# Transposed inputs and transposed layer-0 scores in a two-layer graph attention kernel

## What was changed

The host lays out x, adj and the weights transposed and in the order of the partitions; x comes twice, transposed (`xT_in`) and natural. GpSimd splits xT into its high and low part, from SBUF. Layer 0's scores are computed with keys on the partitions, so that the exponentials, masked by the transposed adj, can go into the product with v0 as they are: the transposition of p0 is gone from TensorE. The value product has two more columns (258): one holds the key bias of each row, and in the second product a column of ones gives the row sums, whose reciprocal is taken when the product is read. For this, v0 and a0 take two banks (`twin`) that g, k, x1T and r share. The lists of the engines are in another order.

```diff
 TENSOR_ORDER = """
 transpose:0
 scores:0 v1
 scores:1 transpose:1 g
 scores:2 x1T transpose:2 attend_last r
 scores:3 q
-scores:4 transpose:3 s0
-scores:5 k transpose:4 v0 transpose:5
-scores:6 y p0T
-scores:7 transpose:6 transpose:7 xT attend_first a0
+scores:4 transpose:3 v0
+scores:5 s0 transpose:4 k transpose:5
+scores:6 y
+scores:7 transpose:6 transpose:7 attend_first a0
 """
 SCALAR_ORDER = """
...
 exp:2 q copy:2 r copy:3
-exp:3 oT p0 k copy:4 v0
-exp:4 copy:5
-exp:5 p0T xT copy:6
+exp:3 oT v0 copy:4 p0
+exp:4 k copy:5
+exp:5 p0T copy:6
 exp:6 copy:7
 exp:7
 """
 VECTOR_ORDER = """
...
-mask:2 rows copy:1
+mask:2 copy:1
 mask:3 q oT copy:2 copy:3
-mask:4 p0m copy:4 k
-mask:5 copy:5 v0 copy:6
+mask:4 rows v0 copy:4
+mask:5 p0m copy:5 k copy:6
 mask:6 h1 p0T stats1
-mask:7 copy:7 xT h0
+mask:7 copy:7 h0
 """
 GPSIMD_ORDER = """
...
-neg:3
+neg:3 xT_hi
 neg:4 oT_lo
-neg:5
+neg:5 xT_lo
...
-        v1_ps, r_ps, k_ps, p0T_ps = [work[0]] * 4
-        g_ps, q_ps, v0_ps, xT_ps = [work[1]] * 4
-        x1T_ps, s0_ps, y_ps, a0_ps = [work[2]] * 4
+        work2 = bank("work2")
+        twin = ctx.enter_context(nc.psum_tensor("twin", [P, 2, 512], F32))
+        work0, work1 = (twin[:, i, :].rearrange("p (a n) -> p a n", a=2) for i in range(2))
+        g_ps, k_ps = work0, work0
+        x1T_ps, r_ps = work1, work1
+        v1_ps, q_ps, s0_ps, y_ps = [work2] * 4
+        v0_ps, a0_ps = twin, twin
...
+                def coming_xT_hi():
+                    pool.wait_ge(xT_landed[coming.parity], coming.count_of_parity())
+                    if (coming + (-2)).started:
+                        pool.wait_ge(s0_full, (coming + (-2)).count())
+                    pool.nop(nofuse=True)
+                    nc.gpsimd.tensor_copy(xT_hi[coming.parity][:], xT_in[coming.parity][:]).then_inc(xT_hi_done, 1)
...
                 def front_v0():
-                    wait_setup(pe, front, "wv0")
-                    pe.wait_ge(xT_lo_done, front.count())
-                    if mid.started:
-                        pe.wait_ge(q_lo_done, mid.count(C))
+                    wait_split(pe, front, "wv0")
+                    wait_once(pe, front, biases_done)
+                    pe.wait_ge(g_lo_done, front.count(C))
+                    if tail.started:
+                        pe.wait_ge(r_done, tail.count())
...
                 def mid_k():
-                    wait_setup(pe, mid, "wk1")
-                    if tail.started:
-                        pe.wait_ge(r_done, tail.count())
+                    wait_split(pe, mid, "wk1")
+                    pe.wait_ge(x1T_lo_done, mid.count())
+                    if front.valid:
+                        pe.wait_ge(row_bias_done, front.count())
+                        pe.wait_ge(v0_lo_done, front.count())
...
-                def front_p0T():
-                    if mid.started:
-                        pe.wait_ge(k_lo_done, mid.count(C))
-                    transposes(p0T_ps, p0m, lambda c: pe.wait_ge(p0m_done, front.count(C, c + 1))).then_inc(p0T_full, 1)
...
                 def front_mask():
-                    dve.wait_ge(adjf_landed[front.parity], front.count_of_parity())
-                    for c in range(C):
-                        dve.wait_ge(p0_done, front.count(C, c + 1))
-                        nc.vector.tensor_tensor_reduce(p0m[:, c, :], p0[:, c, :], adj_front[front.parity][:, c, :], 1.0, 0.0,
-                                                       ALU.mult, ALU.add, sum0[:, c:c + 1]).then_inc(p0m_done, 1)
-                    dve.wait_ge(p0m_done, front.count(C))
-                    nc.vector.reciprocal(rsum0[:], sum0[:]).then_inc(rsum0_done, 1)
+                    dve.wait_ge(pair_landed[front.parity], front.count_of_parity())
+                    dve.wait_ge(p0_done, front.count(C))
+                    nc.vector.tensor_tensor(p0m[:], p0[:], adjT_front[front.parity][:], ALU.mult).then_inc(p0m_done, 1)
...
                 def front_h0():
                     dve.wait_ge(x_plus_done, front.count())
-                    dve.wait_ge(rsum0_done, front.count())
+                    dve.wait_ge(a0_full, front.count())
+                    nc.vector.reciprocal(rsum0[:].unsqueeze(2), a0_ps[:, :, D:D + 1]).then_inc(rsum0_done, 1)
                     if mid.started:
                         dve.wait_ge(x1_done, mid.count(C))
-                    residual(front, h0, a0_ps, rsum0, x_plus, a0_full, h0_done)
+                    dve.wait_ge(rsum0_done, front.count())
+                    residual(front, h0, a0_ps[:, :, 0:D], rsum0, x_plus, a0_full, h0_done)
```

More of the change, by code:

```diff
@@ L96 @@
 """
-SETUP = ("m0", "biases", "wv0", "wq1", "wk1", "wv1", "wo1", "out_bias")
-SPLIT = tuple(name for name in SETUP if name not in ("biases", "out_bias"))
+SPLIT = ("wv0", "wq1", "wk1", "wv1", "wo1")
 TENSOR_FILL = {
-    -3: "xT setup:m0 setup:biases",
-    -2: "g setup:wv0 s0 v0 setup:wq1 p0T xT a0",
-    -1: "g setup:wk1 x1T setup:wv1 setup:wo1 q s0 k v0 setup:out_bias p0T xT a0",
+    -3: "setup:m0 setup:biases",
+    -2: "g v0 s0 a0",
+    -1: "g v0 x1T q s0 k setup:out_bias a0",
 }
 SCALAR_FILL = {
-    -3: "xT setup:m0",
-    -2: "g setup:wv0 p0 v0 p0T setup:wq1 xT",
-    -1: "g setup:wk1 x1T setup:wv1 q setup:wo1 p0 k v0 p0T xT",
+    -3: "setup:wv0 setup:m0",
+    -2: "g v0 setup:wq1 p0 setup:wk1 p0T",
+    -1: "g v0 x1T q p0 k setup:wv1 p0T setup:wo1",
 }
 VECTOR_FILL = {
-    -3: "xT setup:m0 setup:biases",
-    -2: "g setup:wv0 rows p0m v0 p0T setup:wq1 xT h0",
-    -1: "stats0 norm0 g setup:wk1 x1T rows setup:wv1 q setup:wo1 p0m k v0 p0T setup:out_bias xT h0",
-}
+    -3: "setup:m0 setup:biases",
+    -2: "g rows v0 p0m p0T h0",
+    -1: "stats0 g norm0 rows v0 x1T q p0m k p0T setup:out_bias h0",
+}
+GPSIMD_FILL = {
+    -3: "xT_hi xT_lo setup:wv0",
+    -2: "x_plus xT_hi xT_lo setup:wq1 setup:wk1",
+    -1: "rstd0 xT_hi xT_lo x_plus setup:wv1 setup:wo1",
+}
+AUG = D + 2
 class Graph:
@@ L164, in sem @@
             return ctx.enter_context(nc.semaphore(name))
[L167 to L171, removed]
+        folded = sb("folded", [2, C, D])
+        wq0_sb, wk0_sb = folded[:, 0], folded[:, 1]
+        wv0_sb = sb("wv0_sb", [C, D])
@@ L172, in build @@
+        layer1_sb = sb("layer1_sb", [4, C, D])
+        plain = {"wv0": wv0_sb, "wq1": layer1_sb[:, 0], "wk1": layer1_sb[:, 1], "wv1": layer1_sb[:, 2], "wo1": layer1_sb[:, 3]}
+        wide = lambda n: AUG if n == "wv0" else D
+        w_hi = {n: sb(n + "_hi", [C, wide(n)], F32R) for n in ("m0", *SPLIT)}
+        w_lo = {n: sb(n + "_lo", [C, wide(n)], F32R) for n in ("m0", *SPLIT)}
         ident = sb("ident", [P])
-        bq0_col, bk0_col, bq1_col, bk1_col, bv1_col = (sb(n, [C]) for n in ("bq0_col", "bk0_col", "bq1_col", "bk1_col", "bv1_col"))
@@ L174, in build @@
-        bv0_row, bo1_row = sb("bv0_row", [D]), sb("bo1_row", [D])
+        cols = sb("cols", [5, C])
+        bq0_col, bk0_col, bq1_col, bk1_col, bv1_col = (cols[:, i] for i in range(5))
+        rows = sb("rows", [2, D])
+        bv0_row, bo1_row = rows[:, 0], rows[:, 1]
         out_bias = sb("out_bias", [D])
         g_bias = sb("g_bias", [C])
-        key_row = sb("key_row", [D])
         key_const = sb("key_const", [1])
         minus_half = sb("minus_half", [C])
-        x_sb = [sb(f"x{i}", [C, D]) for i in range(2)]
@@ L183, in build @@
-        adj_front = [sb(f"adj_front{i}", [C, N]) for i in range(2)]
+        xT_in = [sb(f"xT_in{i}", [C, N]) for i in range(2)]
+        pair_in = [sb(f"pair_in{i}", [2, C, N]) for i in range(2)]
+        adjT_front = [pair_in[i][:, 0] for i in range(2)]
+        x_sb = [pair_in[i][:, 1] for i in range(2)]
         x_plus = sb("x_plus", [C, D])
-        xT_hi, xT_lo = sb("xT_hi", [C, N], F32R), sb("xT_lo", [C, N], F32R)
+        xT_hi = [sb(f"xT_hi{i}", [C, N], F32R) for i in range(2)]
+        xT_lo = [sb(f"xT_lo{i}", [C, N], F32R) for i in range(2)]
@@ L233, in build @@
         oT_ps = bank("oT_ps")
-        work = [bank(f"work{i}") for i in range(3)]
-        v1_ps, r_ps, k_ps, p0T_ps = [work[0]] * 4
-        g_ps, q_ps, v0_ps, xT_ps = [work[1]] * 4
-        x1T_ps, s0_ps, y_ps, a0_ps = [work[2]] * 4
-        x_landed, adjf_landed, adjh_landed = ([sem(f"{n}{i}") for i in range(2)] for n in ("x_landed", "adjf_landed", "adjh_landed"))
+        work2 = bank("work2")
[5 more added lines that the diff above has]
+        v0_ps, a0_ps = twin, twin
+        xT_landed, pair_landed, adjh_landed = ([sem(f"{n}{i}") for i in range(2)] for n in ("xT_landed", "pair_landed", "adjh_landed"))
         stacked = [[sem(f"stacked{i}_{r}") for r in range(PER_GROUP)] for i in range(2)]
         out_stored = [sem(f"out_stored{i}") for i in range(2)]
-        folded_landed, bias0_landed, value_landed, qk_landed, layer1_landed = (
-            sem(n + "_landed") for n in ("folded", "bias0", "value", "qk", "layer1"))
+        folded_landed, cols_landed, rows_landed, value_landed, layer1_landed = (
+            sem(n + "_landed") for n in ("folded", "cols", "rows", "value", "layer1"))
```

(139 more changed lines are left out.)

210 lines of the change are left out of this document (103 added, 107 removed).

## The program it belongs to

```python
def layer0(x, adj):                      # one head of 256
    q, k, v = x @ Wq.T + bq, x @ Wk.T + bk, x @ Wv.T + bv
    w = adj * exp(q @ k.T)
    return (w / w.sum(-1, keepdims=True)) @ v

def layer1(x, adj):                      # 8 heads of 32
    s = heads(q(x)) @ heads(k(x)).T * 32 ** -0.5 * (adj + adj)
    return merge(softmax(s) @ heads(v(x))) @ Wo.T + bo

x = layernorm(x + layer0(x, adj))
x = layernorm(x + layer1(x, adj))
```

## The kernel as it stood

| | |
|---|---|
| median of 3 runs | 751.64 us |
| profiled execution, its span | 753.6 us |
| TensorE (PE) busy | 703.3 us (93%) |
| weight loads (PEld) busy | 635.2 us (84%) |
| VectorE (DVE) busy | 645.7 us (86%) |
| ScalarE (ACT) busy | 563.9 us (75%) |
| GpSimd (POOL) busy | 318.5 us (42%) |
| queue of the data's transfers | 53.7% of 16 engines |
| granted TensorE clock | 9 tenths or more in all but the last slice |
| VectorE's first store of x1 in two steps that follow each other | 331.06 and 353.08 us |
| one head's two score matmuls, in the chain | 0.24 us |
| GpSimd: idle ahead of neg_max, waiting for VectorE | 362.2 us |

### One profiled run, no edit

The page is one execution under the profiler, slowest core; times in us unless marked ns, Lnnn a source line. Parts: engine busy times, 40 slices in busy tenths (PEclk is TensorE's granted clock), DMA queues, the critical chain, the costliest instruction groups (busy, mean ns, idle before and its releaser), DMA issues.

```text
span 753.6 us, 22516 instructions
## 1 busy us (share of the span) xinstructions
PE 703.3 (93%) x6192; PEld 635.2 (84%) x6192; DVE 645.7 (86%) x2289; ACT 563.9 (75%) x1677; POOL 318.5 (42%) x711
## 2 busy tenths in 40 slices
PE   6789999999999999999999999999999999999783
PEld 6778898888889988888898888889888888988661
DVE  1788989999998999999899999989999999999761
ACT  2457888777778887777878777788878778788672
POOL 1123533454454345545434454543445454344433
PEclk9999999999999999999999999999999999999997
DMA  5166555546665454666555456655545665554440
GB/s 167 43 155 155 130 136 142 138 130 162 167 156 127 129 138 130 155 167 163 129 126 138 130 149 167 167 127 132 138 130 141 167 167 131 133 139 100 122 117 29
DMA packets 79445, 103.06 MB, mean 137 GB/s; under 512 B 11840, under 2 KB 46656, under 8 KB 79424
## 3 DMA queue, kind: packets, MB, share of 16 engines
q1 hardware_dynamic: 78608, 102.28, 53.7%
q10 hardware_dynamic: 816, 0.53, 0.2%
HBM read 27.27 MB, written 8.39 MB: 47 GB/s over the span
## 4 chain that ended last, share of the span: by engine, by line
PE 42%; DVE 17%; ACT 13%; issue 13%; POOL 11%; DMA 1%; SPq 1%; POOLq 1%; DVEq 1%; ACTq 0%
PE work L491 20%; PE pT_ps L500 7%; ACT probs L725 5%; POOL rstd L411 5%; PE oT_ps L570 4%; DVE masked L853 4%; DVE x L974 4%; PE work L500 4%; PE score_ps L587 3%; POOL out L423 3%; PE work L646 3%; ACT pT L732 2%; ACT parts L769 1%; ACT p L779 1%; DVE p0T_lo L834 1%
## 5 line engine op out<-in xcount | busy, mean ns | idle before, releaser
L725 ACT ACTIVATE probs<-masked,neg_max 128x256 f32<-128x256 f32 x512 | 257.2, 509 | 81.8 <-POOL neg_max L431 61.6
L431 POOL TENSOR_SCALAR neg_max<-row_max 128x2 f32<-128x2 f32 x256 | 56.1, 219 | 369.5 <-DVE row_max L853 362.2
L853 DVE CUSTOM_DVE_ANT_0 masked<-score_ps,adj_heads 128x256 f32<-128x256 f32 x512 | 195.2, 419 | 10.1 <-PE score_ps L587 6.1
L500 PE MATMUL pT_ps<-ident,probs 128*128 128x128 f32 x1024 | 149.6, 273 | 1.8 <-ACT probs L725 1.0
L500 PEld LDWEIGHTS pT_ps<-ident,probs 128*128 128x128 f32 x1024 | 116.8, 140 | 4.9 <-issue 1.2
L587 PE MATMUL score_ps<-stacks 128*128 128x256 f32 x512 | 113.6, 304 | 2.8 <-DMA stacks<-parts 2.7
L732 ACT COPY pT<-pT_ps 128x512 f32<-128x512 f32 x192 | 114.2, 595 | 2.6 <-PE pT_ps L500 2.5
L725 ACT ACTIVATION_READ_ACCUMULATOR probs<-masked,neg_max 128x1 f32 x512 | 100.0, 195 | 0.0
L587 PEld LDWEIGHTS score_ps<-stacks 128*128 128x128 f32 x512 | 78.4, 191 | 3.7 <-DMA stacks<-parts 2.5
L500 PE MATMUL work<-ident,x 128*128 128x128 f32 x256 | 47.6, 289 | 27.4 <-DVE x L974 22.0
L570 PE MATMUL oT_ps<-pT,v 128*32 128x256 f32 x1024 | 69.2, 388 | 0.7 <-ACT pT L732 0.7
(11 more groups left out here) (130 smaller groups left out, 2215.1 us busy)
## 6 DMA issues: line engine op xcount, KB each, us to landing
stacks<-parts SPq DMA_DIRECT2D x512, 128.0 KB, 2.3
x<-in_x SPq DMA_DIRECT2D x32, 256.0 KB, 2.8
adj_front<-in_adj SPq DMA_DIRECT2D x32, 256.0 KB, 3.0
adj_heads<-in_adj SPq DMA_DIRECT2D x32, 256.0 KB, 3.4
out_x<-out SPq DMA_DIRECT2D x32, 256.0 KB, 2.3
wk_sb<-in_L_gnn_Wk_w ACTq DMA_DIRECT2D x1, 256.0 KB, 4.0
wq_sb<-in_L_gnn_Wq_w SPq DMA_DIRECT2D x1, 256.0 KB, 4.3
wv_sb<-in_L_gnn_Wv_w ACTq DMA_DIRECT2D x1, 256.0 KB, 5.1
```

The lines of the kernel that those rows point to most:

```text
L431: nc.gpsimd.tensor_scalar(neg_max[:, h, :], row_max[:, h, :], -SCALE, 0.0, ALU.mult, ALU.add).then_inc(neg_max_done, 1)
L500: mm = nc.tensor.transpose(dst[:, a, c * P:(c + 1) * P], src[:, c, a * P:(a + 1) * P], ident[:])
L725: nc.scalar.activation(probs[h % RING][:, c, :], masked[h % RING][:, c, :], ACT.Exp, bias=neg_max[:, h, c:c + 1], scale=SCALE, accum_out=r ...
L853: nc.vector.tensor_tensor_reduce(masked[h % RING][:, c, :], score_ps[h % 2][:, c, :], adj_heads[g.parity][:, c, :], 1.0, LOWEST, ALU.mult, ...
```

## Timing with the edit

Slower: a run takes 9.4% more time than it did.

The changed kernel takes 823.44 us (median of 4 runs, 818.17 to 827.59) against 751.87 us in the same runs: 1.0938 times as long, with a 95% interval of 1.0881 to 1.0995. It is slower, as forecast, but by 72 us and not by 31, and it lies outside the range. The profiled execution is the shortest of the four (818.17 us), so the profile shows 62.8 of the 72 us.

The account below looks back on a forecast made before the run. The prediction took a loop through all engines, 22.02 us a graph, as the bound. Thirty steps at 1.4 us add 42 us; less some 5 of setup and drain and unseen slack, about 30 to 35 net: 783 us, range 738 to 803.

Parts of the forecast that it names:

- TensorE waits for r: Value product v0, sharing a bank with r: TensorE ready at 337.4 to 337.6 us, r's copy ends at 338.36.
- k comes 3.4 us late, about 2.0 us of that is absorbed, 1.4 us reach the end: VectorE's key remainder starts later, three operations now precede it; 1.4 us a step reach the next x1, 42 in thirty.
- Some 5 us of shorter setup and drain: Before and behind the steady loop: setup and drain shorten by some 5 us, set against the 42 us.
- Slack that takes off some more: In the loop: some slack the prediction couldn't see also reduces the 42 us, leaving about 30 to 35 net.
- The 0.88 us a graph that TensorE saves become waiting: TensorE, late in the step: removed transpositions of x and p0 save 0.88 us a graph, which become waiting.

## Looking back

### Why the prediction had the right sign and too small a size

**The main cause.** The change reorders layer 0's value product v0, its scores, layer 1's key product k and the exponentials p0 in the in-order lists of the engines, and the waits this makes cost more than the work that it saves. The kernel before with that order alone, and with its own inputs, transpositions and row sums, took 825.63 us, against 752.08 us for the kernel before in the same runs and 823.44 us for the whole change. The other way round, the changed kernel with all its products, columns and splits, and only its lists put in another order, took 779.85 us, 44 of the 72 us less. That leaves 28 us, of which some 11 us lie ahead of the first steady steps. Two things limit this. The kernel before in the new order has a wait that the change does not have (its transposition of p0 waits for k), so the two losses are alike and not the same. And the better order was not tried in the kernel before, which may gain from it too.

**TensorE waits for r: right.** The prediction said that v0 would be held up because it shares a bank with r, the broadcast row sums of the heads, whose copy stands behind q's on ScalarE, by some 0.8 to 1.0 us. The trace after has 0.91 us. With the copy moved ahead of q the wait was gone and the kernel took 805.35 us; with a collision on VectorE that this brought removed too, 790.26 us.

**k comes 3.4 us late, about 2.0 us of that is absorbed, 1.4 us reach the end: right in kind, too small.** k's remainder came 3.67 us later, and VectorE's work that had followed it took up 1.9 us. Head 7's maximum came 1.79 us later and the next x1 1.77 us later. This is the term of the sum that was mis-sized. The trace also shows a second wait that the prediction did not price: VectorE stands 1.4 us a step idle for p0, which comes late for the same reason, and does the rest of the stretch nearly without a gap from there; k held it up by only 0.27 us more. So what set the end was p0 and k together, not k alone. That term was given as 42 us in thirty steps; measured in the profile it is 1.88 us a step, 49 us in 26 steps and 56 us in thirty.

**Some 5 us of shorter setup and drain: the wrong way.** The changed kernel took 2.6 us more up to the first store of x1, 7.8 us more up to the third, and 1.3 us more behind the last. TensorE was less busy at the start, and its granted clock was lower. The same 20 us of both kernels (window, its length, then each engine's busy time, and the mean granted clock, the share of the transfers and their GB/s); the kernel before first:

```profile
20.00:40.00 20.00, 16.22 (x117) 14.76 (x116) 14.56 (x43) 9.24 (x23) 2.32 (x4) 0.91 0.14 41
```

```profile
20.00:40.00 20.00, 10.88 (x52) 9.66 (x52) 6.99 (x16) 3.37 (x8) 5.44 (x7) 0.74 0.12 40
```

In the kernel with the new order but the old setup the first two stores came at 28.38 and 47.55 us, as before the change (28.47 and 47.80 us); so the late start comes with the new inputs, setup and order of filling, and not with the order of the loop. The clock alone does not explain it: in the changed kernel with its lists in the better order the mean granted clock was 1.00 and 0.91 in the first two stretches of 20 us, as before the change, and the first store came at 34.09 us. In the kernels with the new setup, whose lists for filling are the same, the first store came at 31.11 to 34.91 us, so this term differs by some 4 us between executions whose lists up to there are alike. Which of its parts makes the start late was not taken apart.

**Slack that takes off some more: not there.** Six or so microseconds were deducted for slack that could not be seen, and nothing in the trace gives them back. So the miss from 783 to 823 us adds up as follows: some 17 us between the first and the last store of x1 (58.9 us, where the sum had 42), 9 us in setup and drain (3.9 us longer, where it had 5 shorter), 5 to 6 us of slack, and 9 us that are in no term, since the medians differ by 72 us and the two profiled executions by 62.8.

**The 0.88 us a graph that TensorE saves become waiting: right in kind.** TensorE was busy for 691.9 us after and 703.3 us before, which is only 0.36 us a graph (the ends of matmuls are modelled). After the change it waits 0.55 us in a step for p0's remainder ahead of layer 0's last product, a wait that the profile before does not show, and 24.8 us for x1 in 25 steps, where it had 16.0 us in 27.

**What was ruled out, and what stays open.** The added operations are not the main cause, since the order alone in the kernel without them loses as much, and other lists with all of them in place give back 44 us. One of them does collide: with p0m earlier, GpSimd's split of x ran at the same time and p0m took 1.60 us; with the split two heads earlier p0m took 0.69 us and the kernel 790.26 us, not 805.35. In the changed kernel itself p0m took 0.76 us, so this cost hardly shows there. The clock is ruled out for the loop: the mean granted clock was 1.00 in the 26 steps before and after. Of the 1.88 us, the reorderings tried give back 1.34 us; the last 0.54 us go with 2.0 us more of VectorE's waits a step than before (3.5 and 1.5 us) against some 1.5 us less of its work, and whether they belong to the shared banks or to an order not yet found is open.

### What to carry to other kernels

In a pipeline of in-order engines that wait on each other in a loop, work that is taken away counts only if the wait behind it goes too: read a change of order by following each moved product to the engine that is next to need it, and add the waits of that engine, not the busy times. Two products that share a bank of PSUM are an order that somebody else's evacuation decides; when a product becomes wider than a bank, list what it now has to wait for. And the start of a pipeline has to be counted on its own: here it became longer although TensorE had less to do in it.

### What the runs showed of the hardware

VectorE's product of two tiles in SBUF (128x512, float32) took 0.69 us in each of 26 steps in which GpSimd's subtraction of two SBUF tiles was out of its way, and 1.60 us in each of 26 steps in which that subtraction had begun 0.2 us earlier. In the changed kernel, where the product begins 0.2 us ahead of the subtraction's end, it took 0.76 us. The Trainium skill, page "SBUF — State Buffer", section "Who interferes with whom", says that a VectorE instruction with two SBUF inputs contends with a GpSimd instruction that reads SBUF, and that the order of issue decides which of the two is held up. The trace agrees: the subtraction, which began first, took 1.28 us as it does elsewhere, and the product ended 0.54 us after it.

From 20 to 40 us the mean granted clock of TensorE was 0.74 in the changed kernel and 0.91 before, so in part of the stretch it ran at 1.2 and not at 2.4 GHz; TensorE had been busy for 12.07 of the first 20 us there, and for 14.26 us before the change. In the changed kernel with its lists in the better order (779.85 us) the clock from 20 to 40 us was 0.91 too, after 13.11 busy us in the first 20.
